# A recommendation tower's step on one core: far products of two blocks in one matmul stack, the bias moved into a sum, gathers spread over all steps

**Profiler page.** One profiled execution on the slowest core, in us unless ns is written; L12 is line 12 of the kernel. 1 busy time (PEld: TensorE's weight loads), 2 busy tenths in 40 slices (PEclk: granted clock), 3 DMA queues, 4 the chain that ended last, 5 costly groups with the idle time before them and its releaser, 6 DMA issues.

```text
span 2273.3 us, 33826 instructions
## 1 busy us (share of the span) xinstructions
PE 2204.3 (97%) x7512; PEld 1362.7 (60%) x7512; DVE 2026.6 (89%) x1942; ACT 1455.7 (64%) x2081; POOL 1780.7 (78%) x911
## 2 busy tenths in 40 slices
PE   0899999999999999999999999999999999999999
PEld 0466666666666666666666666666666666666665
DVE  0799999999999999999999999999999999999997
ACT  0566666666666666666666666666666666666665
POOL 6588868887788877888778887888778887677673
PEclk9999999999999999999999999999999999999999
DMA  3656556566566565565566565566655665555660
GB/s 87 153 149 161 144 146 162 141 154 160 133 161 158 138 155 155 139 162 155 137 160 151 146 161 142 150 161 145 150 158 139 154 163 135 154 153 134 159 162 0
DMA packets 231372, 330.87 MB, mean 146 GB/s; under 512 B 45681, under 2 KB 78961, under 8 KB 231218
## 3 DMA queue, kind: packets, MB, share of 16 engines
q1 hardware_dynamic: 223154, 322.22, 55.2%
q0 software_dynamic: 8192, 8.40, 2.2%
HBM read 313.66 MB, written 16.78 MB: 145 GB/s over the span
## 4 chain that ended last, share of the span: by engine, by line
PE 96%; POOL 2%; issue 1%; DMA 0%; SPq 0%; ACT 0%; DVE 0%; ACTq 0%; POOLq 0%; DVEq 0%
PE out L584 20%; PE out L601 19%; PE out L610 19%; PE out L603 18%; PE out L617 10%; PE out L590 6%; PE out L595 2%; PE base L575 1%; POOL emb L284 1%; POOL low L280 0%; SPq L232 0%; DMA features_by_row<-turned_x 0%; PE full_ps L697 0%; ACT high L347 0%; PE out L677 0%
## 5 line engine op out<-in xcount | busy, mean ns | idle before, releaser
L280 POOL TENSOR_TENSOR low<-full,high 128x1024 fp32r<-128x1024 f32 x640 | 1524.3, 2392 | 409.0 <-ACT high L347 391.7
L347 ACT ACTIVATE high<-full 128x1024 fp32r<-128x1024 f32 x640 | 671.0, 1048 | 358.5 <-DVE full L464 358.1
L601 PE MATMUL out<-high,w_high 128*128 128x512 f32 x1792 | 773.4, 432 | 3.8 <-ACT high L347 3.8
L464 DVE TENSOR_TENSOR full<-hid,feat 128x1024 f32<-128x1024 f32 x640 | 762.9, 1206 | 0.4 <-ACT hid L353 0.4
L603 PE MATMUL out<-high,w_low 128*128 128x512 f32 x1792 | 708.0, 395 | 0.0
L610 PE MATMUL out<-low,w_high 128*128 128x512 f32 x1792 | 631.2, 433 | 1.3 <-POOL low L280 1.3
L584 PE MATMUL out<-prod,w_sb 128*128 128x512 f32 x1024 | 485.2, 597 | 15.2 <-DVE prod L443 15.2
L474 DVE TENSOR_TENSOR low<-full_ps,high 128x1024 fp32r<-128x1024 f32 x256 | 310.6, 1213 | 158.6 <-ACT high L347 158.6
L601 PEld LDWEIGHTS out<-high,w_high 128*128 128x128 f32 x1792 | 336.7, 188 | 134.7 <-ACT high L347 34.3
L610 PEld LDWEIGHTS out<-low,w_high 128*128 128x128 f32 x1792 | 329.4, 192 | 137.4 <-issue 62.5
L603 PEld LDWEIGHTS out<-high,w_low 128*128 128x128 f32 x1792 | 337.1, 188 | 100.8 <-issue 30.6
(11 more groups left out here) (77 smaller groups left out, 794.9 us busy)
## 6 DMA issues: line engine op xcount, KB each, us to landing
feat<-features_by_row SPq DMA_DIRECT2D x2304, 128.0 KB, 3.2
features_by_row<-turned_x SPq DMA_DIRECT2D x256, 64.0 KB
emb<-in_tbl_dram,ids_now POOLq DMA_INDIRECT x224, 3.7
full<-in_w_dram SPq DMA_DIRECT2D x1, 1024.0 KB, 7.3
emb<-in_tbl_dram,ids_sb POOLq DMA_INDIRECT x32, 2.5
emb<-in_wt_dram SPq DMA_DIRECT2D x1, 512.0 KB, 5.7
w_sb<-in_w_fwd_dram SPq DMA_DIRECT2D x1, 256.0 KB, 3.1
prod<-in_w_rev_dram SPq DMA_DIRECT2D x1, 256.0 KB, 3.0
```

The costliest lines, as they stand in the source:

```text
L280: nc.gpsimd.tensor_tensor(low[:, j, :, :], full[:, BY_POOL.index(i), :, :], high[:, j, :, :].bitcast(fp32), op=ALU.subtract).then_inc(low_ ...
L347: nc.scalar.activation(high[:, j, :, :], src, ACT.Copy).then_inc(high_ready, 1)
L464: nc.vector.tensor_tensor(full[:, n, :, :], hidden, partners, op=ALU.mult).then_inc(full_ready, 1)
L601: nc.tensor.matmul(out1[par][:, :], w1_high[:, j, half, :], high[:, j, half, :], start=False, stop=False)
```

**Old kernel.**

| what | value |
| --- | --- |
| time, median of 3 runs | 2273.49 us (2272.05 to 2273.7) |
| the profiled execution: time, span | 2275.12 us, 2273.3 us |
| TensorE (PE) busy | 2204.3 us, 97% |
| TensorE weight loads (PEld) busy | 1362.7 us, 60% |
| VectorE (DVE) busy | 2026.6 us, 89% |
| ScalarE (ACT) busy | 1455.7 us, 64% |
| GpSimd (POOL) busy | 1780.7 us, 78% |
| GpSimd's low parts idle before them, waiting for ScalarE's rounding | 391.7 us in 640 low parts |
| share of TensorE in the chain that ended last | 96% |
| share of the main DMA queue, of 16 engines | 55.2% |
| granted TensorE clock | 0.998 |

**Task.**

```python
def _cin_layer(h, x0, W, b):
    z = jnp.einsum('bhd,bmd->bhmd', h, x0).reshape(bsz, H * M, d)
    out = jnp.einsum('bcd,oc->bod', z, W) + b[None, :, None]
    return jax.nn.relu(out)
out0 = _cin_layer(inputs, inputs, W0, b0)
next_hidden = out0[:, :half, :]
direct0 = out0[:, half:, :]
direct1 = _cin_layer(next_hidden, inputs, W1, b1)
result = jnp.concatenate([direct0, direct1], axis=1)
return jnp.sum(result, axis=-1)
...
h = jnp.concatenate([z, dense_ctx], axis=1)
h = jnp.maximum(h @ W_top1 + b_top1, 0.0)
h = jnp.maximum(h @ W_top2 + b_top2, 0.0)
y = h @ W_top3
```

**Modification.**

1. The far product now has 16 distinct products for each block (the two weights of a pair of features are added at the start). Two blocks, 32 rows, are made at a time by GpSimd in every odd step, three times over: 96 rows and two rows of ones form a stack of low, high and high parts, which meets weights of high, high and low parts in one float32r matmul for each block. VectorE's far product is gone; ScalarE rounds the stack, GpSimd makes the low rows, and six loads for two steps bring the operands.
2. Layer 1's bias matmul is gone: relu(x + b) = max(x, -b) + b. The sum takes max(x, -b), and 16 b is added at the start.
3. Gathers: three in even steps and one in odd ones, in all steps, beginning four steps before the group.
4. The transposition stands before `layer0(t + 1, 1)` instead of after the far matmul, and the copy of its result one rounding later.

```diff
@@ sync @@
+            def load_far():
+                for r in range(3):
+                    for half in range(2):
+                        src = bass.AP(scratch, half * Q // 2 * N, [[2 * F * N, 2], [N, Q // 2], [1, N]])
+                        sp.dma_start(far_x[Q * r:Q * r + Q, half, :], src).then_inc(far_loaded, 16)
...
                     store_x(t + 3, 1 - par)
+                    if par == 0:
+                        wait(sp, x_stored, 32 * (t + 4))
+                        load_far()
@@ gpsimd @@
+            def far_product(t):
+                wait(pool, far_loaded, FAR_LOADED // 2 * (t + 2))
+                wait(pool, far_split, t)
+                nc.gpsimd.tensor_tensor(far[:, :], far_x[:, 0, :], far_x[:, 1, :], op=ALU.mult).then_inc(far_made, 2)
+            def far_low(t):
+                wait(pool, far_rounded, t + 2)
+                nc.gpsimd.tensor_tensor(far_stack[0:Q, :], far[0:Q, :],
+                                        far_stack[0:Q, :].bitcast(fp32), op=ALU.subtract).then_inc(far_split, 2)
...
+            def gathers_of(c):
+                first = (c - AHEAD) % BPG // 2 * 4
+                return range(first, first + 3) if c % 2 == 0 else range(first + 3, first + 4)
...
+                    if far_too:
+                        far_product(t + 1)
                     for n, i in enumerate(BY_POOL):
                         low_part(t, i)
-                        if n in (0, 2, 3) and more and f < F:
-                            gather(f, 1 - par, ids_now[:, 1 - par, f:f + 1])
-                            f += 1
+                        if n == 0 and far_too:
+                            far_low(t + 1)
+                        if todo and (n in (0, 3) and c % 2 == 0 or n == 2):
+                            f = todo.pop(0)
+                            gather(f, to, ids_now[:, to, f:f + 1])
...
+            for f in range(8):
+                gather(f, 1, ids_now[:, 1, f:f + 1])
+            far_product(0)
+            far_low(0)
@@ scalar @@
+            def round_far(t):
+                wait(act, far_made, t + 2)
+                wait(act, out0_ready, t)
...
+                nc.scalar.activation(far_stack[0:3 * Q, :], far[:, :], ACT.Copy).then_inc(far_rounded, 2)
...
                 round_pair(t, 1)
+                if par == 1 and not (known(t) and t == T - 1):
+                    round_far(t + 1)
...
                 round_pair(t, 2)
                 round_pair(t, 3)
+                round_pair(t, 4)
                 if not (known(t) and t >= T - 3):
                     copy_x(t + 3, 1 - par)
-                round_pair(t, 4)
                 round_pair(t, 5)
@@ vector @@
-                nc.vector.scalar_tensor_tensor(a, out1[par][:, :], 0.0, a, op0=ALU.max, op1=ALU.add)\
+                nc.vector.scalar_tensor_tensor(a, out1[par][:, :], b1_minus[:, 0:1], a, op0=ALU.max, op1=ALU.add)\
...
                     products0(t + 1, 1 - par, 1)
-                    far_product(t + 1, 1 - par)
@@ tensor @@
             def layer0_far(t, par):
-                wait(pe, far_ready, t + 1)
-                nc.tensor.matmul(out0[:, :], w0_far_sb[:, :], far[:, par, :], start=False, stop=True)\
+                wait(pe, far_split, t + 2 - par)
+                nc.tensor.matmul(out0[:, :], w0_stack[:, par, :], far_stack[:, :], start=False, stop=True)\
                     .then_inc(out0_ready, 1)
-            def bias1(t, par):
-                wait(pe, pooled1, t - 1)
-                nc.tensor.matmul(out1[par][:, :], b1_stack[:, :], ones[:, :], start=True, stop=False)
...
-                bias1(t, par)
                 by_high(t, par, 0)
                 if more:
                     layer0(t + 1, 0)
                 by_low(t, par, 0)
                 by_high(t, par, 1)
+                if not (known(t) and t >= T - 3):
+                    turn_features(t + 3, 1 - par)
                 if more:
                     layer0(t + 1, 1)
                     layer0_far(t + 1, 1 - par)
-                if not (known(t) and t >= T - 3):
-                    turn_features(t + 3, 1 - par)
                 by_low(t, par, 1)
```

More of the change, by code:

```diff
@@ L33, in cin_tower_program @@
     GATHERED = 16 * F
+    STACK = 3 * Q + 2
+    FAR_LOADED = 16 * 6
     POOLED, BYDVE, PLAIN = "low by GpSimd", "low by VectorE", "plain"
@@ L62, in cin_tower_program @@
         w0_sb = sb("w0_sb", [P, Z0, P])
-        w0_far_sb = sb("w0_far_sb", [2 * Q, P])
+        w0_far_sb = sb("w0_far_sb", [STACK, 2, 2, P])
+        w0_stack = sb("w0_stack", [STACK, 2, P], fp32r)
         w1_plain_sb = sb("w1_plain_sb", [P, 2, P])
@@ L66, in cin_tower_program @@
         w1_low = sb("w1_low", [P, NSP, 2, P], fp32r)
[L67 to L70, removed]
+        b1_sb = sb("b1_sb", [P, 1])
+        b1_minus = sb("b1_minus", [P, 1])
+        b1_sum = sb("b1_sum", [P, 1])
         bt1_sb = sb("bt1_sb", [P, J1])
@@ L78, in cin_tower_program @@
         prod0 = sb("prod0", [P, Z0 // 2, 2, N])
-        far = sb("far", [2 * Q, 2, N])
+        far_x = sb("far_x", [3 * Q, 2, N])
+        far = sb("far", [3 * Q, N])
+        far_stack = sb("far_stack", [STACK, N], fp32r)
         prod1 = sb("prod1", [P, 2, N])
@@ L127, in cin_tower_program @@
         w1_split = sem("w1_split")
+        w0_stack_rounded = sem("w0_stack_rounded")
+        w0_stack_split = sem("w0_stack_split")
         b1_loaded = sem("b1_loaded")
-        b1_rounded = sem("b1_rounded")
-        b1_split = sem("b1_split")
+        b1_scaled = sem("b1_scaled")
         ones_set = sem("ones_set")
         acc_cleared = sem("acc_cleared")
+        acc_biased = sem("acc_biased")
         top_loaded = sem("top_loaded")
@@ L141, in cin_tower_program @@
         prod0_used = sem("prod0_used")
-        far_ready = sem("far_ready")
+        far_loaded = sem("far_loaded")
+        far_made = sem("far_made")
+        far_rounded = sem("far_rounded")
+        far_split = sem("far_split")
         out0_ready = sem("out0_ready")
@@ L206, in _ @@
             sp.dma_start(w0r_sb, w0_rev).then_inc(w0_loaded, 16)
-            sp.dma_start(w0_far_sb[:, :], w0_far).then_inc(w0_loaded, 16)
+            sp.dma_start(w0_far_sb[:, :, :, :], w0_far).then_inc(w0_loaded, 16)
             sp.dma_start(b1_sb[:, :], b1).then_inc(b1_loaded, 16)
@@ new lines, in far_low, with pick_ids @@
+            def far_low(t):
+                wait(pool, far_rounded, t + 2)
+                nc.gpsimd.tensor_tensor(far_stack[0:Q, :], far[0:Q, :],
+                                        far_stack[0:Q, :].bitcast(fp32), op=ALU.subtract).then_inc(far_split, 2)
+            def pick_ids(g, par):
+                nc.gpsimd.tensor_copy(ids_now[:, par, :], ids_sb[:, bass.ds(g * F, F)]).then_inc(ids_picked, 1)
+            AHEAD = BPG - 4
+            def gathers_of(c):
+                first = (c - AHEAD) % BPG // 2 * 4
+                return range(first, first + 3) if c % 2 == 0 else range(first + 3, first + 4)
@@ L293, in group @@
+            def group(g, par):
                 for c in range(BPG):
                     t = g * BPG + c
-                    if more and c == 0:
-                        wait(pool, ids_picked, g + 1)
+                    late = c >= AHEAD
+                    more = not (known(g) and g + (2 if late else 1) >= G)
+                    to = par if late else 1 - par
+                    todo = list(gathers_of(c)) if more else []
+                    if more and c == AHEAD:
+                        wait(pool, gathered, GATHERED * (g + 2))
+                        pick_ids(g + 2, par)
+                        wait(pool, ids_picked, g + 2)
+                    far_too = c % 2 == 1 and not (known(g) and t == T - 1)
+                    if far_too:
+                        far_product(t + 1)
@@ L305, in _ @@
                 gather(f, 0, ids_sb[:, f:f + 1])
-            nc.gpsimd.memset(ones[:, :].bitcast(fp32), 1.0).then_inc(ones_set, 1)
-            nc.gpsimd.memset(far[:, :, :], 1.0).then_inc(ones_set, 1)
+            nc.gpsimd.memset(far_stack[:, :].bitcast(fp32), 1.0).then_inc(ones_set, 1)
+            nc.gpsimd.memset(acc1[:, :], 0.0).then_inc(acc_cleared, 1)
             nc.gpsimd.memset(acc0[:, :], 0.0).then_inc(acc_cleared, 1)
-            nc.gpsimd.memset(acc1[:, :], 0.0).then_inc(acc_cleared, 1)
-            group(0, 0, True)
-            group(1, 1, True)
+            pool.wait_ge(gathered, GATHERED)
+            pick_ids(1, 1)
+            pool.wait_ge(ids_picked, 1)
+            for f in range(8):
+                gather(f, 1, ids_now[:, 1, f:f + 1])
+            far_product(0)
+            far_low(0)
+            group(0, 0)
+            group(1, 1)
             with pool.Fori(1, G // 2 - 1) as pair:
[L313 to L316, removed]
+                group(pair * 2, 0)
+                group(pair * 2 + 1, 1)
+            group(G - 2, 0)
+            group(G - 1, 1)
         @block.scalar
@@ L332, in copy_x @@
                         wait_features(act, part, t - 2, par)
+                    if par == 0:
```

(66 more changed lines are left out.)

**Predicted.** TensorE was taken to bound the kernel, GpSimd then a near equal; a step of 17.0 us was to become 15.75, so 128 x 1.25 = 160 us off 2273.5 gave 2113 us, between 2080 and 2165.

**Effect.** Change in run time: +29.4%.

The changed kernel takes 2943.02 us (median of 4 runs, 2934.23 to 2947.67) against 2273.18 us: a ratio of 1.2943, 95% interval 1.2912 to 1.2974. It is 670 us slower where 160 us less were forecast. The profiled execution took 2944.01 us, its span is 2942.2 us, the mean granted clock 0.857.

What follows compares the result with a forecast made beforehand.

Steps and rivals of the forecast that it cites:

- six extra loads in two steps: DMA queues: the extra loads, six in two steps, meet a DMA share of 0.57 and should fit.
- TensorE's step: TensorE, busy for all of a 17.0 us step: 0.42 + 0.19 + 0.81 = 1.4 us off, to about 15.6 us.
- GpSimd nearly as long: GpSimd takes over as a near equal: 31.2 us for two steps with small gaps, thus 15.6 us a step.
- its pieces: TensorE: bias matmul 0.42 us deleted, first matmul behind it 0.43 to 0.24, far product 1.05 to 0.24.
- the start: Before the loop: nearly unchanged, since the eight early gathers run while the first block is stored and loaded.
- GpSimd's far operations: GpSimd: two far operations on half the columns in two steps, 1.2 us each as an estimate.
- ScalarE's wait for the transposed block: ScalarE before its copy: the 2.87 us wait should go, with the transposition earlier and the copy one rounding later.
- The way to end slower: Narrow GpSimd operations cost 2.4 us like wide ones, GpSimd and TensorE wait in turn: 17.1 us a step, 2290 us; slower 0.03.

**Why the prediction was wrong.**

The forecast was 2113 us in place of 2273; measured were 2943.02 us, 29% more than before.

**The main cause** is the shape of six added loads (64 KB each, for two steps), whose source had the two blocks as outermost dimension. They ran on two of the sixteen DMA engines: a DMA share of 0.11 to 0.13 at 41 to 43 GB/s while they were alone. With 16 rows outermost and the blocks inside, and the rows of the weights reordered to match, the kernel took 2142.38 us, 0.942 (0.9405 to 0.9436) of the time before. Nothing else had been changed, so 801 us are the price of that order. In the trace the loads' semaphore was updated three times a load with the blocks outermost and sixteen times with the rows outermost.

**The step that failed** is the sentence that six extra loads in two steps meet a DMA share of 0.57 and should fit. The share is a mean over sixteen engines, and it was read as room for any load. For loads on two engines the price is their 393,216 bytes at some 40 GB/s (at 41 GB/s 9.6 us, an estimate), and 15.6 us were measured from first issue to use, beside feature loads. GpSimd stood ready for them 1.8 us after the first of the six was issued. The pattern stood in the diff.

**How the loads cost time.** GpSimd, in order, stood 13.4 us on average before each of 64 far products, and ScalarE and TensorE behind it. That is not all: with the loads kept but read by nobody the changed kernel still took 2611.73 us, without them 2098.75 us. With the loads kept, ScalarE's copy of a transposed block stood 10.2 us once in two steps, about 6 us for the far loads, which its own wait still names, and 4 us more for feature loads. The two busy engines delay every other load that has a part on them: the longest feature load took 12.6 us to land in the changed kernel, against 4.5 before. And the kernel before, with the same loads added and read by nobody, took 2873.47 us, for the most part in VectorE's wait for a feature load (10.6 us once in two steps; about 3 us of it, as an estimate, because that load is also issued later). My first account after the result, GpSimd's wait alone, had been too narrow.

**What was right, and two misses that offset each other.** TensorE's step was to fall by 1.4 us, from 17.0 to 15.6, and with GpSimd nearly as long to end at 15.75, likeliest, or 15.5 to 15.9. Without the added loads in the loop its pieces came as summed: bias from 0.42 to nothing, the first matmul behind it from 0.43 to 0.24, far matmul from 1.05 to 0.23, and, not in the sum, the transposition from 0.26 to 0.11 at its new place. The step was 15.40 us on the mean, below the range, for 16.96 before: 124 steps save 193 us. But the start, forecast as nearly unchanged, was 18 us longer, since ScalarE's third copy waits for the first of the added loads (34.0 us) and holds up what is behind it. Together that is the measured 175 us, so it is in part luck that this kernel's 2098.75 us lies in the range 2080 to 2165. With rows outermost the step was 15.79 us, the start 12 us longer, the time 2142.38 us, in the range too. GpSimd's far operations were estimated at 1.2 us and took 1.26 and 1.27. ScalarE's wait for the transposed block, which should go, fell from 351.7 us in all to 97.2 without the loads and 120.0 with rows outermost.

**The way to end slower** that was named, narrow GpSimd operations at the price of wide ones, did not occur. GpSimd and TensorE did wait in turn, but for a late load.

**A loss by the clock** came with the pauses: behind 11.36 us in which TensorE waited for GpSimd, it had 0.50 granted (1.2 GHz), and a rounded matmul took 0.43 us for 0.23 to 0.24. The mean granted clock was 0.857; with rows outermost 0.999.

**What is left** between 2142.38 us with rows outermost and 2098.75 us without the loads is 44 us: a step longer by 0.39 us (48 us in 124 steps) and a start shorter by 6 us. GpSimd still stands 1.2 us on the mean before the far product with rows outermost, as store, issue and landing end a little after it is ready. That is more than the 0.8 us lost in two steps, so it can cover the loss; that it is the whole cause was not shown. With each load cut in two instead (12 loads, 5.4 us of issuing for 3.8) that wait was 2.6 us on the mean and the kernel took 2245.55 us.

**Open:** why twelve small loads on two engines (2738.13 us, one run) did better than six (2943.02 us); and how much of the loss in the kernel before with the loads added is their place and how much the two engines.

**What to carry to other kernels.**

For every new load read the outermost dimension of both sides before its bytes: a "2 blocks x 16 rows" pattern should be written as 16 rows x 2 blocks, and the order of rows put right in the weights. A mean DMA share tells nothing of room on single engines; a plateau of the share at a small fraction of one, with a rate as small, is the sign of such a load. And a load that nobody reads is not free: the engines that it fills hold up the loads behind it, whose slack is counted from their own issue to their first reader.

**What the runs showed of the hardware.**

- The far loads' semaphore was updated three times a load where the source had two blocks outermost (1152 times for 384 loads) and sixteen times where it had 16 rows outermost (6130 for 384): a count in the trace that tells such loads apart.
- Two DMA engines carried 37 to 48 GB/s, while all sixteen moved 245 in the stretch shown; a dead load of 384 KB in two steps on two engines made the kernel before 26% slower (2873.47 us); how much of this is their place in the queue was not parted.
- The transposition's piece of the chain is 0.26 us behind the 64-row far matmul and 0.11 us between 128-row matmuls; a 98-row float32r matmul of 512 columns is 0.23 us, as a 128-row one, while the 64-row bias matmul took 0.42.
- The profile names "issue" as what ended 59 of 64 waits for the far loads (785.4 us), and the DMA only in five: a wait put down to "issue" right before an instruction that reads a loaded tile is worth checking against the landing. Here all 64 ended 0.1 to 0.2 us after it.
